# A two-layer expert kernel: the first unit's own tiles sorted by matrix products, the router fed with raw rows, loads in another order

## The edit

The first unit's 8 own tiles no longer take the way through DRAM. VectorE compares a row's rank within its expert with 1 to 128 (`sort_rows`), TensorE multiplies the rows with the matrix that this gives (`sort_unit`), and ScalarE copies the product to where the transposing load used to put it (`sorted_in`). Tiles 8 to 14 of that unit, and all other units, are scattered and loaded as before. The router takes transposed raw rows, with its weights centred by a product, and its logits are multiplied by the inverse deviation afterwards. The bias b1 enters by a second product in the fold instead of by 16 row DMAs. Blank rows, batches 2 and 3 and attention's weights are loaded later, and the ticks of the beginning are laid out anew; constants of GpSimd come in another order (not shown), as do the buffers' and semaphores' declarations.

```diff
-    ROUTE_CLOSE = dict(stats=0, var=1, root=2, scale=3, norm=4, hi=6, turn=6, xT=7, lo=7, logits=8, copy=9)
-    ROUTE_WIDE = dict(stats=0, var=1, root=1, scale=3, norm=3, hi=5, turn=8, xT=9, lo=8, logits=11, copy=12)
-    PICK_CLOSE = dict(choose=0, count=3, place=4, slots=5, names=6, scatter=6)
+    ROUTE_CLOSE = dict(stats=0, turn=0, var=1, xT=1, root=2, scale=2, logits=2, norm=3, copy=4, hi=5, lo=6)
+    ROUTE_WIDE = dict(stats=0, turn=1, var=1, root=1, xT=2, scale=3, norm=3, logits=4, copy=5, hi=5, lo=7)
+    PICK_CLOSE = dict(choose=0, count=1, place=2, slots=3, scatter=4, names=6)
     PICK_WIDE = dict(choose=0, count=3, place=4, slots=5, names=7, scatter=6)
     ATT = dict(first=0, second=2, stats=4, var=5, norm=7, bias=9, turn=11, xT=12, kv=14, v=15, query=14, q=15, qq=16,
...
+    ROUTE_LEN, PICK_LEN, ATT_LEN = 6, 6, 29
 
     ARRIVE = 22
-    route0 = {0: 0, 1: 16, 2: 25, 3: 49}
-    pick = {0: 10, 1: 26, 2: 38, 3: 65}
-    fold_at = {(0, 0): 9, (0, 1): 9, (0, 2): 14, (0, 3): 14, (1, 0): 15, (1, 1): 15, (1, 2): 16, (1, 3): 23}
-    up_hi_at = {(0, 0): 11, (0, 1): 12, (0, 2): 13, (0, 3): 14, (1, 0): 15, (1, 1): 16, (1, 2): 17, (1, 3): 24}
-    up_lo_at = {(0, 0): 17, (0, 1): 17, (0, 2): 18, (0, 3): 18, (1, 0): 21, (1, 1): 21, (1, 2): 22, (1, 3): 24}
-    begin = {0: 30}
+    route0 = {0: 0, 1: 11, 2: 23, 3: 45}
+    pick = {0: 5, 1: 16, 2: 29, 3: 51}
+    fold_at = {(0, 0): 4, (0, 1): 7, (0, 2): 7, (0, 3): 7, (1, 0): 8, (1, 1): 10, (1, 2): 11, (1, 3): 12}
+    up_hi_at = {(0, 0): 6, (0, 1): 7, (0, 2): 7, (0, 3): 8, (1, 0): 9, (1, 1): 11, (1, 2): 12, (1, 3): 13}
+    up_lo_at = {(0, 0): 9, (0, 1): 9, (0, 2): 9, (0, 3): 9, (1, 0): 10, (1, 1): 12, (1, 2): 13, (1, 3): 14}
+    begin = {0: 10}
+
+    sort_at = {j: begin[0] + 2 * j - (3 if j else 2) for j in range(E)}
+    LOAD0 = 19
...
+            if u == 0:
+                return [(E, E + 2), (E + 2, E + 4), (E + 4, tiles[0])]
             return [(k, min(k + CHUNK, tiles[u])) for k in range(0, tiles[u], CHUNK)]
...
-        fold_ps = (up_ps[0], up_ps[1], up_ps[2], down_ps[0], down_ps[1], ps_b, ps_c, ps_b)
+        fold_ps = (up_ps[0], up_ps[1], up_ps[2], down_ps[0], down_ps[1], up_ps[2], down_ps[0], down_ps[1])
...
-            def load_b1_rows(g):
-                es = slice(g * HALF * P, (g + 1) * HALF * P)
-
-                sp.wait_ge(w1_lo, CH * (g + 1))
-                sp.wait_ge(b1_lo, 1)
-                for h in range(2):
-                    for c in range(CH):
-                        sp.dma_start(w1_s[h][c][0:1, es], b1_s[h][c:c + 1, es]).then_inc(b1_row[g], 16)
+            def load_b1(part, g):
+                r = 32 * part + g * CH
+                sp.dma_start(b1_raw[r:r + CH, :].rearrange("c (e n) -> c e n", e=HALF),
+                             b1[g * HALF:(g + 1) * HALF].rearrange("e (c n) -> c e n", c=CH)).then_inc(b1_in, 16)
 
...
             load_x(0)
-            sp.dma_start(wr[:, :], w_router).then_inc(wr_in, 16)
-            sp.dma_start(wr_top[:, :], w_router[0:1, :].to_broadcast((P, E))).then_inc(wr_in, 16)
+            sp.wait_ge(bias_room, 1)
+            for part in range(2):
+                for g in range(2):
+                    load_b1(part, g)
             sp.dma_start(b_r[:, :], row(b_router).to_broadcast((P, E))).then_inc(br_in, 16)
-            sp.dma_start(b1_raw[:, :].rearrange("c (e n) -> c e n", e=E), b1.rearrange("e (c n) -> c e n", c=CH)).then_inc(b1_in, 16)
-            sp.wait_ge(consts, 4)
-            load_blank(0)
+            sp.wait_ge(bias_room, 2)
             for half in (0, 32):
                 sp.dma_start(b2_raw[half:half + 1, :], b2.rearrange("(a e) d -> a (e d)", a=1)).then_inc(b2_in, 16)
+            sp.wait_ge(consts, 6)
+            load_blank(0)
...
-            load_blank(1)
-            load_x(2)
-            load_x(3)
-            sp.dma_start(wqkv[:, :], w_qkv).then_inc(qkv_in, 16)
-            sp.dma_start(wqkv_top[:, :], w_qkv[0:1, :].to_broadcast((P, 3 * D))).then_inc(qkv_in, 16)
-            sp.dma_start(wout[:, :], w_out).then_inc(wo_in, 16)
-            sp.dma_start(b_o[:, :], row(b_out).to_broadcast((P, D))).then_inc(wo_in, 16)
-            load_b1_rows(0)
...
+                if n == 12:
+                    load_blank(1)
+                if n == LOAD0:
+                    load_sorted(0)
+                    load_x(2)
+                    load_x(3)
+                if n == 24:
+                    load_attention()
                 for u in due(n, begin, -9):
-                    load_sorted(u)
-                    if u == 0:
-                        load_b1_rows(1)
+                    if u:
+                        load_sorted(u)
...
+            def sorted_in(j):
+                act.wait_ge(u_sort, j + 1)
+                s.activation(xT[0][:, :, j * P:(j + 1) * P], ps_b[:, 0:2 * P].rearrange("p (h n) -> p h n", h=2), ACT.Copy).then_inc(u_in, 1)
...
-                s.activation(xnT[:, i % 2, :], ps_a[:, :], ACT.Copy).then_inc(r_xT, 1)
+                s.activation(xrT[:, i % 2, :], ps_a[:, :], ACT.Copy).then_inc(r_xT, 1)
...
+            s.dma_start(wr[:, :], w_router).then_inc(wr_in, 16)
             load_up(0)
             load_up(1)
...
-                if n == 9:
-                    biases_hi()
+                if n == 2:
+                    b1_high()
+                if n == 10:
+                    b2_high()
+                for j in due(n, sort_at, 2):
+                    sorted_in(j)
...
             def fold_router():
-                dve.wait_ge(wr_in, 32)
-                v.tensor_tensor(wr[:, :], wr[:, :], wr_top[:, :], ALU.subtract).then_inc(wr_ok, 1)
+                dve.wait_ge(wr_mm, 1)
+                v.tensor_copy(wr_c[:, :], ps_b[:, 0:E]).then_inc(wr_ok, 1)
...
+            def b1_low():
                 dve.wait_ge(b1_hi, 1)
-                v.scalar_tensor_tensor(out=b1_s[1][:, :], in0=b1_raw[:, :], scalar=W1_SCALE, in1=b1_s[0][:, :],
+                v.scalar_tensor_tensor(out=b1_s[32:64, :], in0=b1_raw[32:64, :], scalar=W1_SCALE, in1=b1_s[32:64, :],
                                        op0=ALU.mult, op1=ALU.subtract).then_inc(b1_lo, 1)
...
+            def sort_places():
+
+                pre = ps_c[:, 64:64 + TB * E].rearrange("p (t e) -> p t e", e=E)
+                v.scalar_tensor_tensor(out=local[:, :, :], in0=pre, scalar=1.0, in1=mask16[:, 0:TB, :], op0=ALU.add, op1=ALU.mult).then_inc(u_pos, 1)
+
+            def sort_rows(j):
+                dve.wait_ge(u_pos, 1)
+                if j >= 2:
+                    dve.wait_ge(u_sort, j - 1)
+                v.tensor_tensor(sort_s[:, j % 2, :, :], iota1[:, :].unsqueeze(1).to_broadcast((P, TB, P)),
+                                local[:, :, j:j + 1].to_broadcast((P, TB, P)), ALU.is_equal).then_inc(u_pick, 1)
...
-                v.tensor_tensor(lg[:, b * TB:(b + 1) * TB, :], ps_c[:, 0:TB * E].rearrange("p (t e) -> p t e", e=E),
-                                b_r[:, :].unsqueeze(1).to_broadcast((P, TB, E)), ALU.add).then_inc(r_lgc, 1)
+                tt = slice(b * TB, (b + 1) * TB)
+                v.tensor_tensor(lg[:, tt, :], ps_c[:, 0:TB * E].rearrange("p (t e) -> p t e", e=E),
+                                rstd[:, cols(l, b)].unsqueeze(2).to_broadcast((P, TB, E)), ALU.mult).then_inc(r_raw, 1)
+                dve.wait_ge(r_raw, order(l, b) + 1)
+                v.tensor_tensor(lg[:, tt, :], lg[:, tt, :], b_r[:, :].unsqueeze(1).to_broadcast((P, TB, E)), ALU.add).then_inc(r_lgc, 1)
...
-                        fold_router()
+                if n == 3:
+                    b1_low()
...
                 for u in pick_due(n, "place"):
                     place(u)
+                    if u == 0:
+                        sort_places()
...
-                if n == 33:
+                for j in due(n, sort_at, 0):
+                    sort_rows(j)
+                if n == 11:
+                    b2_low()
+                if n == 30:
                     fold_qkv()
...
             def route_turn(l, b):
                 i = order(l, b)
-                pe.wait_ge(r_xn, i + 1)
+                if l:
+                    pe.wait_ge(a_res, b + 1)
+                else:
+                    pe.wait_ge(x_in[b], 16)
                 if i:
                     bank_is_read("turn", i)
                 else:
-                    pe.wait_ge(consts, 21)
+                    pe.wait_ge(consts, 3)
                 for t in range(TB):
-                    r = nc.tensor.transpose(ps_a[:, t * P:(t + 1) * P], xn[:, i % 2, t, :], ident[:, :])
+                    r = nc.tensor.transpose(ps_a[:, t * P:(t + 1) * P], res[:, b * TB + t, :], ident[:, :])
                 r.then_inc(r_T, 1)
+
+            def centre_router():
+                pe.wait_ge(wr_in, 16)
+                pe.wait_ge(consts, 4)
+                mm(ps_b[:, 0:E], no_mean[:, :], wr[:, :], start=True, stop=True).then_inc(wr_mm, 1)
 
...
                 if i == 0:
                     pe.wait_ge(wr_ok, 1)
                 pe.wait_ge(r_xT, i + 1)
-
```

(41 more changed lines are left out.)

## What the kernel has to compute

```python
def ffn(x, W_router, b_router, W1, b1, W2, b2):        # 8 experts, 2 of them for each row
    flat_x = x.reshape(-1, D)
    logits = flat_x @ W_router + b_router
    top_vals, top_idx = jax.lax.top_k(logits, 2)
    # softmax over the two chosen logits, nought for the others
    for e in range(8):
        expert_mask = jnp.any(top_idx == e, axis=-1)
        h = jax.nn.relu(flat_x @ W1[e] + b1[e])        # 128 -> 512
        y = h @ W2[e] + b2[e]                          # 512 -> 128
        final_output = final_output + y * (router_weights[:, e] * expert_mask)[:, None]
    return final_output

def attention(x, Wqkv, bqkv, Wout, bout):
    q, k, v = jnp.split(x @ Wqkv + bqkv, 3, axis=-1)
    q, k = q / norm(q), k / norm(k)
    return (q * jnp.sum(k * v, axis=-2, keepdims=True)) @ Wout + bout

x = x + 0.5 * ffn(layernorm(x), ...)
x = x + attention(layernorm(x), ...)
x = x + 0.5 * ffn(layernorm(x), ...)
```

## Baseline

| what | value |
|---|---|
| time, median of 3 runs | 327.36 us (326.31 to 328.22) |
| time of the profiled execution | 330.98 us |
| span of the profiled execution | 329.2 us |
| TensorE busy | 267.0 us, 81% of the span |
| VectorE, ScalarE, GpSimd busy | 125.2, 126.7, 130.9 us |
| granted TensorE clock, mean | 0.941 |

### One profiled run, no edit

The page is one execution under the profiler, slowest core; times in us unless marked ns, Lnnn a source line. Parts: engine busy times, 40 slices in busy tenths (PEclk is TensorE's granted clock), DMA queues, the critical chain, the costliest instruction groups (busy, mean ns, idle before and its releaser), DMA issues. The chain is left out here.

```text
span 329.2 us, 8111 instructions
## 1 busy us (share of the span) xinstructions
PE 267.0 (81%) x2824; PEld 246.0 (75%) x2824; DVE 125.2 (38%) x584; ACT 126.7 (38%) x280; POOL 130.9 (40%) x160
## 2 busy tenths in 40 slices
PE   0764798799888989989989988999889988889300
PEld 0423697698878989979988987898889878878300
DVE  3386634135152206632474237431325214104320
ACT  2644522444236624654265336452244422323000
POOL 8045365405534620045523544044541664450260
PEclk9996699999999979999999999997999999999855
DMA  7994712922392217212154211711581258221330
GB/s 205 345 317 146 134 58 66 153 79 56 80 169 74 65 49 123 73 52 64 58 104 115 77 53 51 176 42 43 96 170 40 76 110 166 73 79 34 114 77 11
DMA packets 64303, 33.49 MB, mean 102 GB/s; under 512 B 35943, under 2 KB 60296, under 8 KB 64266
## 3 DMA queue, kind: packets, MB, share of 16 engines
q1 hardware_dynamic: 59114, 22.48, 30.6%
q0 software_dynamic: 4096, 8.40, 9.3%
q10 hardware_dynamic: 1056, 2.10, 1.9%
HBM read 10.00 MB, written 15.07 MB: 76 GB/s over the span
## 5 line engine op out<-in xcount | busy, mean ns | idle before, releaser
L1055 PE MATMUL bank<-w_s,h_s 128*128 128x128 f32 (+1 forms) x960 | 138.3, 287 | 6.9 <-issue 6.3
L1055 PEld LDWEIGHTS bank<-w_s,h_s 128*128 128x128 f32 x960 | 120.0, 195 | 12.0 <-issue 10.0
L570 ACT ACTIVATE h_s<-bank 128x512 f32<-128x512 f32 x120 | 69.4, 594 | 142.7 <-PE bank L1037 93.9
L493 POOL DMA_INDIRECT back<-y_rows,slot_i x64 | 60.6, 947 | 101.9 <-DMA y_rows<-y_sb 47.5
L479 POOL DMA_INDIRECT x_rows<-x_s,slot_i x64 | 63.0, 984 | 85.8 <-issue 40.6
L1035 PE MATMUL bank<-xT,w_s 128*128 128x128 f16 x480 | 90.3, 223 | 4.3 <-issue 3.5
L1036 PE MATMUL bank<-xT,w_s 128*128 128x128 f16 x480 | 90.3, 223 | 2.6 <-issue 2.5
L1037 PE MATMUL bank<-xT,w_s 128*128 128x128 f16 x480 | 90.4, 223 | 2.5 <-issue 2.5
L806 DVE COPY y_sb<-bank 128x128 f32<-128x128 f32 x120 | 34.5, 290 | 149.4 <-PE bank L1057 112.6
L1035 PEld LDWEIGHTS bank<-xT,w_s 128*128 128x128 f16 (+1 forms) x480 | 48.3, 101 | 8.2 <-issue 5.9
L1036 PEld LDWEIGHTS bank<-xT,w_s 128*128 128x128 f16 (+1 forms) x480 | 47.9, 100 | 4.9 <-issue 4.8
(11 more groups left out here) (108 smaller groups left out, 207.8 us busy)
## 6 DMA issues: line engine op xcount, KB each, us to landing
y_rows<-y_sb SPq DMA_DIRECT2D x56, 128.0 KB
w_raw<-in_L_ffn_W ACTq DMA_DIRECT2D x2, 1024.0 KB, 8.5
w_s<-in_L_ffn_W SPq DMA_DIRECT2D x8, 256.0 KB, 4.9
x_rows<-nought SPq DMA_DIRECT2D x2, 960.0 KB, 10.7
res<-in_L_attn_x SPq DMA_DIRECT2D x4, 256.0 KB, 3.9
x_rows<-x_s,slot_i POOLq DMA_INDIRECT x64
back<-y_rows,slot_i POOLq DMA_INDIRECT x64, 2.5
out<-res SPq DMA_DIRECT2D x3, 256.0 KB
```

The lines of the kernel that those rows point to most:

```text
L493: g.indirect_dma_start(back[:, b, c, t, :], None, y_rows[u], bass.IndirectOffsetOnAxis(ap=slot_i[:, l, c, b * TB + t:b * TB + t + 1], axis ...
L570: s.activation(h_s[:, q % 3, :], up_ps[q % 3][:, :], ACT.Relu).then_inc(e_hi, 1)
L1055: mm(o[:, 0:D], h_s[:, q % 3, c * P:(c + 1) * P], w2_s[c][:, bass.ds(e, D)], start=(c == 0), stop=False, skip_group_check=True)
```

## On the chip

The kernel now needs 1.4% more time.

| kernel | time, median of 10 runs |
|---|---|
| before | 327.83 us (326.14 to 330.07) |
| after | 334.04 us (329.41 to 335.60) |

The ratio after to before is 1.0138, 95% interval 1.0084 to 1.0193: on this chip the changed kernel is slower. (The ratios leave disturbed runs out and the medians hold all runs, so the two can point a little apart.) The profiled execution of the changed kernel took 336.94 us, more than any of the ten, with a span of 335.0 us, 5.8 us more than the 329.2 us of before.

The account below looks back on a forecast made before the run. The prediction took TensorE to bound the kernel once the first expert product has begun. Its terms, 16.5 - 5 - 5.5 - 1 = 5 us, became 6 with the second layer's shorter routing: 321.4 us, range 315.5 to 326.0.

Parts of the forecast that it names:

- The first product was put near 19 us: At the first unit's start: raw rows and sorting without scatter or load begin the first expert product some 16.5 us earlier.
- The work moved into the stream: In TensorE's stream: 64 sorting products cost 5 us; three folds of W1 and the second batch's transposes, logits and counts about 5.5.
- the term for the round trips between engines at the start: At the first sorted tiles: passing from engine to engine, partly at a low clock, costs 1 us.
- the scatter and load of tiles 8 to 14 would end about 32 us: In the first unit: the tiles still going through DRAM are ready about 32 us, ahead of their use.
- the 5 that the forecast's sum leaves: Gain at the start after costs inside the stream: 16.5 - 5 - 5.5 - 1 = 5 us.
- the end moves by what the stream of products gains: At the kernel's end: nothing in the tail is touched, so the stream's gain, 5 us from the start, carries through.
- a saving for the second layer's shorter routing: In the second layer: shorter routing may save time, raising the total gain from 5 to 6 us.
- The rival named as the strongest: At the second unit: VectorE, overloaded in order, delays slots by 10 us, its first tile is waited for, 330 us; slower 0.11.
- its load, forecast to end about 52: At the second unit: its scatter and load end about 52 us, for a use near 58.

## Afterwards

### Why the prediction was wrong

The forecast was 321.4 us, faster; the kernel took 334.04 us, slower by 1.4%. The main cause has two parts. The lead won at the start, 14.7 us at the first product, was spent to 0.2 us by the third unit (unit 2, counted from 0): between the two, TensorE was busy 8.6 us longer and idle 5.9 us longer than before. And from there to the last tile the changed kernel lost 5.9 us more in the profiled execution, with TensorE's clock at half in more places: mean granted clock 0.94 and 0.95 in the two long stretches, 0.98 in both before. The first part is read from the trace and adds up; that the clock makes the second is supported by the profiles, and what brings the clock down more often is open.

Point by point:

- The first product was put near 19 us, 16.5 us earlier. It came at 20.96 us, 14.7 us earlier. The mechanism was right: mask at 11.69 us (about 11 forecast), slots at 14.29 (13), comparisons of 0.68 us (0.69). ScalarE's copy of the first sorted tile stood behind the bias copy of 1.04 us.
- The work moved into the stream was put at 10.5 us (sorting 5, folds, transposes and logits 5.5). By the timeline, the sorting products behind the first expert product cost 3.9 us, the two folds 2.7, the second batch's routing 2.3: 8.9 us. This was right in kind and a little too large.
- The step that failed first was the term for the round trips between engines at the start, put at 1 us. TensorE waited 2.7 us for ScalarE's copies of sorted tiles and 2.8 us for the rows of batch 2: 5.5 us. The second of these is order alone. The forecast held that the scatter and load of tiles 8 to 14 would end about 32 us. The last scatter was issued by 25.9 us, but the load sits behind a store in SyncE's program and left at 38.26, and batch 2's rows behind it. With the load ahead of that store alone, this wait was gone and the lead at unit 2 was 4.5 us, near the 5 that the forecast's sum leaves; but two further runs with the earlier loads had -0.1 and 1.7 us there, and the unaltered kernel 0.2 and 1.5, so what the order is worth in time is not shown. Nothing of this is seen in the sum of durations; it is seen by walking each queue's order in the diff and asking what stands ahead.
- The step that failed second was "the end moves by what the stream of products gains", with nothing set aside for the clock behind the start. Even the lead of 4.5 us in the run with the earlier loads was gone at unit 5. All profiles with the new, shorter ticks of the second layer's routing, but for one with three edits at once, lost 3 to 5 us from unit 2 to unit 5: 113.0 to 114.8 us at a mean clock of 0.94 or 0.95. The old kernel, the old kernel with attention's one-column products widened to 128 columns, and the changed kernel with the second layer's old ticks took 108.7 to 109.8 us at 0.98 to 1.00. The forecast had counted 1 us as a saving for the second layer's shorter routing, and no run shows one. That the shorter ticks cost these 3 to 5 us is not shown either: with the old ticks half speed came right at unit 5 instead, and from unit 2 to the last tile that run took 207.3 us, no less than others with the new ticks.
- In the changed kernel's first profile, four of the five half-speed stretches between 100 and 300 us begin behind attention's one-column sums, with a pause of 0.5 to 1.0 us ahead of or among them; the fifth, at 277 us, behind two pauses of 0.50 and 1.15 us alone. In the other profiles some begin at the router's products of 8 columns (with attention's products widened, near 204.3 us), and some behind pauses alone (with the earlier loads, near 82.6 us, behind pauses of 0.50 and 1.02 us). The Trainium skill, page "TensorE: Matmul & The Clock Gate", Part 1, says that the slow level is the default and that activity releases it; the trace agrees in that only these two levels are granted, and that full clock comes back in the midst of dense products (at 161.93 us the up products take 0.22 us again, after 0.31).
- That the clock makes the loss behind unit 2 rests on this. From unit 2 to the last tile, the profile without any half speed took 204.0 us; the old kernel, plain and with wide products, with 6.8 and 3.4 us at half speed, 204.6 and 205.0; six profiles of the changed kernel and its variants with 10.2 to 17.1 us, 206.7 to 208.4; and the one with 23.9 us, 210.5. The one without had the one-column products widened, GpSimd's gathers put ahead of its scatters and the early loads put ahead of the first store, all at once; with the last two alone the stretch took 206.7 us, with 13.7 at half speed. So with these two in place the wide products took the half speed away; alone they left the clock from unit 2 to 5 at 0.94, and so did each of the other two edits, with the time within 3 us of 334. The loss does not go one for one: without half speed TensorE was busy 100.3 us of 110 there instead of 106.4 of 113, but idle 9.7 us instead of 6.6. And in time little is clear: the median with all three edits was 330.93 us, with two 331.69, on different chips, and with none 334.04 and 333.04.
- The rival named as the strongest, that the second unit's slots slip by 10 us and its first tile is waited for, did not happen as put: the scatter of unit 1 started at 39.51 us instead of 38.06. But its load, forecast to end about 52, stood in SyncE's queue until 62.7. TensorE did not wait for it, as unit 1 itself began at 64.63 and not near 58; the margin was thin.
- The time of the old kernel differed by chip: 327.83, 326.28, 334.58 and 334.06 us, the changed one's 334.04 and 333.04 us. Where the old kernel took 334.58 us, the changed one was level (ratio 0.9962, 0.9910 to 1.0014), so that it is slower holds for the first chip and not for every one. The granted clocks of the single executions go part of the way: the old kernel's median clock was 0.944 where it took 326.28 us, and 0.934 and 0.936 where it took 334.58 and 334.06. By these it lost some 18, 22 and 21 us of clock (an estimate: one minus the clock, times the span), which covers 3 to 4 of the 8 us. The changed kernel's median clock was 0.930 at 334.04 us and 0.945 at 333.04, some 5 us of clock for 1 us of time. Why the two kernels differ in this stays open.

### What to carry to other kernels

A start that is brought forward on the bounding engine buys only what is left when the work that used idle time there has been charged to the stream; here 8.9 of 14.7 us went that way, and 5.5 more to waits. When ticks are moved, walk the order of every in-order queue, those of SyncE and GpSimd too: a load behind a store that waits for results, or a gather behind a scatter, can cost more than any instruction in the diff (18 us in the old kernel, with its gathers put behind its scatters). And look at where thin products and pauses of TensorE come to lie together: such places are where the clock most often fell to half here, though not at each.

### What the hardware showed that I had not expected

TensorE went to half clock though its longest pause from 50 to 300 us was 1.3 us: 6.8 us of clock were lost from unit 2 to unit 5 (113 us at 0.94) with TensorE busy 106.43 of 113 us. Widening attention's thin products from 1 to 128 columns cost no time that could be measured in the old kernel (ratio 1.0017, 0.9984 to 1.0051). ScalarE's copy of the second sorted tile stood 4.8 us behind the end of the product it needed, with a releaser the profile can't name. It came in every profile of the changed kernel and its variants, ScalarE standing 3.0 to 6.4 us; TensorE waited 2.2 to 2.5 us for it in four of the eight, 0.4 to 1.4 us in three and not at all in one. Its cause was not tried.
